# Ternary feed-forward block: levels as scaled halves, fourth powers for a third quad, new orders

**Profiler page.** The page is one execution under the profiler, slowest core; times in us unless marked ns, Lnnn a source line. Parts: engine busy times, 40 slices in busy tenths (PEclk is TensorE's granted clock), DMA queues, the critical chain, the costliest instruction groups (busy, mean ns, idle before and its releaser), DMA issues.

```text
span 59.4 us, 933 instructions; the slowest of 8 cores (58.7 to 59.4 us)
## 1 busy us (share of the span) xinstructions
PE 53.5 (90%) x319; PEld 41.2 (69%) x322; DVE 49.9 (84%) x98; ACT 43.5 (73%) x52; POOL 9.5 (16%) x23
## 2 busy tenths in 40 slices
PE   1999949999999999999999999999999999989800
PEld 0333439557689799989969497988998777778400
DVE  4349938889999999999999999998999967995630
ACT  5608430879899999999999999999999698700000
POOL 2999990000000000000000000000006000003100
PEclk9999999999999999999999999999999999999999
DMA  0693999999999999999991000000000990000054
GB/s 0 173 252 21 235 152 178 145 154 182 167 160 165 171 168 182 160 185 176 179 157 30 11 0 0 6 0 0 0 0 0 176 176 0 0 0 0 0 197 156
DMA packets 2740, 6.12 MB, mean 103 GB/s; under 512 B 304, under 2 KB 560, under 8 KB 2736
## 3 DMA queue, kind: packets, MB, share of 16 engines
q0 software_dynamic: 2016, 4.72, 50.1%
q1 hardware_dynamic: 720, 1.35, 7.7%
HBM read 9.21 MB, written 0.52 MB: 164 GB/s over the span
## 4 chain that ended last, share of the span: by engine, by line
ACT 34%; DMA 20%; PE 18%; issue 13%; DVE 9%; DVEq 0%; ACTq 0%; POOLq 0%
DMA w_raw<-w_all 12%; ACT w_tern L293 11%; DMA h<-h 8%; ACT z_relu L307 7%; PE acc_ps L669 7%; ACT h L314 7%; ACT h_hi L335 5%; PE mean_ps L602 4%; ACT h L331 3%; DVE w_diff L426 2%; ACT wt L300 2%; DVE h_lo L458 2%; PE acc_ps L677 2%; PE z_ps L689 2%; PE z_ps L618 2%
## 5 line engine op out<-in xcount | busy, mean ns | idle before, releaser
L293 ACT ACTIVATE w_tern<-w_diff 128x1024 int16<-128x1024 bf16 (+2 forms) x13 | 16.3, 1252 | 2.8 <-DVE w_diff L426 2.5
L618 PE MATMUL z_ps<-y_hi,wt 128*128 128x256 f32 x64 | 16.8, 299 | 0.0
L618 PE MATMUL z_ps<-y_lo,wt 128*128 128x256 f32 x64 | 15.7, 282 | 0.0
L618 PEld LDWEIGHTS z_ps<-y_hi,wt 128*128 128x128 f32 x64 | 12.2, 190 | 1.6 <-ACT wt L300 0.8
L618 PEld LDWEIGHTS z_ps<-y_lo,wt 128*128 128x128 f32 x64 | 12.2, 191 | 0.0
L426 DVE TENSOR_TENSOR w_diff<-w_raw,w_off 128x1024 int16<-128x1024 int16 (+2 forms) x13 | 10.4, 809 | 0.1
L300 ACT CAST wt<-w_tern 128x1024 fp32r<-128x1024 bf16 (+2 forms) x9 | 9.4, 1040 | 1.3 <-DVE w_tern L434 1.3
L602 PE MATMUL mean_ps<-w_abs,block_mean 128*128 128x256 bf16 (+2 forms) x50 | 8.9, 295 | 1.1 <-DVE w_abs L404 1.0
L655 PE MATMUL acc_ps<-wt,h_hi 128*128 128x512 f32 x24 | 9.8, 406 | 0.0
L655 PE MATMUL acc_ps<-wt,h_lo 128*128 128x512 f32 x24 | 9.4, 392 | 0.0
L677 PE MATMUL acc_ps<-warm 128*128 128x512 bf16 x19 | 7.6, 550 | 1.3 <-DVE warm L461 1.2
(11 more groups left out here) (59 smaller groups left out, 62.5 us busy)
## 6 DMA issues: line engine op xcount, KB each, us to landing
w_raw<-w_all POOLq DMA_DIRECT2D x4, 512.0 KB, 21.9
w_raw<-w_all POOLq DMA_DIRECT2D x7, 256.0 KB, 12.3
x_sb<-x SPq DMA_DIRECT2D x2, 256.0 KB, 5.2
h<-h POOLq DMA_DIRECT2D x1, 512.0 KB, 4.6
out<-x_sb SPq DMA_DIRECT2D x2, 256.0 KB, 2.1
small_sb<-small SPq DMA_DIRECT2D x1, 291.0 KB, 3.4
w_raw<-w_all POOLq DMA_DIRECT2D x2, 128.0 KB, 7.2
```

The source lines that it names most:

```text
L293: nc.scalar.activation(part(w_tern, c).bitcast(I16), part(w_diff, c).bitcast(BF16), ACT.Tanh, scale=DIGIT_SCALE).then_inc(digit_ready, 1)
L618: mm = nc.tensor.matmul(z_ps[:, q % 2, j * ROWS:(j + 1) * ROWS], fc_stationary(q, j, t), y[:, t, :], start=(t == 0 and y is y_hi), stop=(t ...
```

**Timings so far.**

| | before |
|---|---|
| median, lowest to highest | 61.32 us, 61.19 to 61.46 |
| profiled execution: its time, its span | 61.21 us, 59.4 us (cores 58.7 to 59.4) |
| granted TensorE clock | 0.99 to 1.0 on every core |
| busy PE, DVE, ACT, POOL | 53.5, 49.9, 43.5, 9.5 us |
| chain by engine | ACT 34%, DMA 20%, PE 18%, issue 13%, DVE 9% |

**Computes.**

```python
w = weights[subjects]; y = einsum('bct,bcd->bdt', x, w) + bias          # conditioning

def _ternary_weight(w, group_size):                                     # groups of 64
    wg = w.astype(bfloat16).reshape(-1, group_size)
    scale = clip(mean(abs(wg)), 1e-08)
    q = clip(round(wg / scale), -1.0, 1.0)
    return q * scale

h   = square(relu(y @ ternary(W_fc).T))          # 512 -> 2048
hn  = h * rsqrt(mean(square(h)) + eps)
out = x + hn @ ternary(W_proj).T                 # 2048 -> 512
```

**Change tried.** The level of a group is now kept as -512 times its half, straight from the means; the weight's bits minus the level's bits go to Tanh with a negative scale, and no second subtraction is needed. The factor 512 is taken back in the one-hot rows of the conditioning weights and bias and in the mean square. Quad 2's squares leave TensorE; ScalarE forms its fourth powers, and a second adding DMA, after the first, puts them onto quad 0. Its high part is a copy by VectorE. Chunk 5 becomes direct, chunk 9 gets 3 direct tiles (before 1), chunk 11 gets 2 (before 3). The orders of calls change on all three engines.

```diff
-LEVEL = 0x7BFF
+LIFT = 9
+LEVEL = 0x8000 - (LIFT << 7)
...
-DIRECT = {0: 1, 4: 2, 6: 2, 8: 2, 9: 1, 10: 1, 11: 3, 12: 2}
+DIRECT = {0: 1, 4: 2, 5: 2, 6: 2, 8: 2, 9: 3, 10: 1, 11: 2, 12: 2}
+HIGH_BY_VECTOR = (2,)
...
 # GpSimd
             pool.wait_ge(fourth_ready, 2)
             pool.dma_start(h[:, 0, :, :], h[:, 1, :, :], accum_op=ALU.add).then_inc(added, 16)
+            pool.wait_ge(fourth_ready, 3)
+            pool.wait_ge(added, 16)
+            pool.dma_start(h[:, 0, :, :], h[:, 2, :, :], accum_op=ALU.add).then_inc(added, 16)
...
 # ScalarE, from digit(9) on
-            digit(9)
-            square(2)
-            high(2)
-            widen(9)
-            relu(3)
-            digit(10)
-            square(3)
-            fourth(0)
-            widen(10)
-            fourth(1)
-            digit(11)
-            widen(11)
-            digit(12)
-            high(3)
-            widen(12)
+            digit(9)
+            fourth(0)
+            relu(2)
+            widen(9)
+            square(2)
+            digit(10)
+            relu(3)
+            fourth(1)
+            square(3)
+            widen(10)
+            digit(11)
+            fourth(2)
+            high(3)
+            widen(11)
+            digit(12)
+            widen(12)
...
 # VectorE
-                nc.vector.tensor_scalar(w_half[:, c, 0:n], mean_ps[:, 0:n], HALF_FLOOR, None,
-                                        ALU.max).then_inc(half_ready, 1)
-            def shift(c):
-                nc.vector.tensor_scalar(w_off[:, c % D_BUFS, 0:n], w_half[:, c, 0:n].bitcast(I16), LEVEL, None,
-                                        ALU.subtract).then_inc(off_ready, 1)
+                nc.vector.tensor_scalar(w_level[:, c, 0:n], mean_ps[:, 0:n], HALF_FLOOR, -2.0 ** LIFT, ALU.max,
+                                        ALU.mult).then_inc(level_ready, 1)
...
-                    dve.wait_ge(added, 16)
+                    dve.wait_ge(added, 32)
...
+            def high(q):
+                dve.wait_ge(h_ready, q + 1)
+                nc.vector.tensor_copy(h_hi[:, q, :, :], h[:, q, :, :]).then_inc(h_hi_copied, 1)
...
-            low(1)
-            difference(11)
-            difference(12)
-            scale_direct(10)
-            low(2)
-            scale(11)
-            scale_direct(11)
-            fold(0)
-            scale(12)
-            fold(1)
-            low(3)
-            scale_direct(12)
+            difference(10)
+            scale_direct(9)
+            low(1)
+            level(11)
+            absolute(12)
+            scale(10)
+            difference(11)
+            high(2)
+            low(2)
+            scale_direct(10)
+            level(12)
+            scale(11)
+            difference(12)
+            scale_direct(11)
+            low(3)
+            scale(12)
+            fold(0)
+            fold(1)
+            scale_direct(12)
...
 # TensorE
+            first_product(8, 0)
             means(11)
-            first_product(8, 0)
             first_product(8, 1)
-            squares(2, 2, first=True)
-            means(12)
-            squares(2, 3)
-            squares(2, 1)
             projection(9, 0)
             projection(9, 1)
-            squares(2, 0)
             projection(9, 2)
             projection(9, 3)
-            squares(3, 0)
-            squares(3, 2)
-            squares(3, 3)
+            means(12)
+            squares(3, 0, first=True)
             squares(3, 1)
             projection(10, 0)
             projection(10, 1)
             projection(10, 2)
+            squares(3, 3)
+            squares(3, 2)
             projection(10, 3)
```

More of the change, by code:

```diff
@@ L29 @@
 HALF_FLOOR = round(1e-8 * 2.0 ** 34) * 2.0 ** -35
-LEVEL = 0x7BFF
-LEVEL_VALUE = 255 * 2.0 ** 113
-NEXT_VALUE = 2.0 ** 121
-DIGIT_SCALE = math.atanh(0.5) / ((LEVEL_VALUE + NEXT_VALUE) / 2)
+LIFT = 9
+LEVEL = 0x8000 - (LIFT << 7)
+LEVEL_VALUE = 2.0 ** ((LEVEL >> 7) - 127)
+NEXT_VALUE = LEVEL_VALUE * (1 + 2.0 ** -7)
+DIGIT_SCALE = -math.atanh(0.5) / ((LEVEL_VALUE + NEXT_VALUE) / 2)
 CHUNKS = [
@@ L106, in build_adaln_ffn @@
         w_tern = sb("w_tern", [P, G_BUFS, QUAD], BF16)
-        w_half = sb("w_half", [P, NC, 512], BF16)
-        w_off = sb("w_off", [P, D_BUFS, 512], I16)
+        w_level = sb("w_level", [P, NC, 512], BF16)
         wt = sb("wt", [P, W_BUFS, QUAD], F32R)
@@ L178, in build_adaln_ffn @@
         mean_mm = sem("mean_mm")
-        half_ready = sem("half_ready")
-        off_ready = sem("off_ready")
+        level_ready = sem("level_ready")
         diff_ready = sem("diff_ready")
@@ L191, in build_adaln_ffn @@
         h_hi_ready = sem("h_hi_ready")
+        h_hi_copied = sem("h_hi_copied")
         h_lo_ready = sem("h_lo_ready")
@@ L210, in tiled, with level_of @@
             return ap.rearrange("p (t n) -> p t n", t=TILES)
-        def half_of(c, tiles=TILES):
+        def level_of(c, tiles=TILES):
             n = width(c)
-            return w_half[:, c, 0:n].unsqueeze(1).to_broadcast([P, tiles, n])
+            return w_level[:, c, 0:n].unsqueeze(1).to_broadcast([P, tiles, n])
         def all_direct(c):
@@ L228, in tiles_to_widen, with highs_by_scalar @@
             return TILES - DIRECT.get(c, 0) if c >= FC_CHUNKS else TILES
+        def highs_by_scalar(q):
+            return len([p for p in range(q + 1) if p not in HIGH_BY_VECTOR])
         def wait_final(eng, c):
@@ L305, in relu @@
                     act.wait_ge(h_ready, q)
-                    act.wait_ge(h_hi_ready, q)
+                    act.wait_ge(h_hi_ready, highs_by_scalar(q - 1))
                 nc.scalar.activation(z_relu[:, :], z_ps[:, q % 2, :], ACT.Relu).then_inc(relu_done, 1)
@@ L357, in _ @@
             digit(0)
+            digit(1)
             y_high(0)
-            digit(1)
             y_high(1)
@@ L364, in _ @@
             widen(1)
+            digit(3)
             widen(2)
-            digit(3)
             digit(4)
             widen(3)
+            digit(5)
             relu(0)
-            digit(5)
+            square(0)
+            digit(6)
             high(0)
-            square(0)
-            widen(5)
-            digit(6)
+            digit(7)
+            digit(8)
             relu(1)
-            digit(7)
+            widen(7)
             square(1)
             high(1)
-            widen(7)
-            digit(8)
+            digit(9)
+            fourth(0)
             relu(2)
-            digit(9)
+            widen(9)
             square(2)
-            high(2)
-            widen(9)
+            digit(10)
             relu(3)
-            digit(10)
+            fourth(1)
             square(3)
-            fourth(0)
             widen(10)
-            fourth(1)
             digit(11)
+            fourth(2)
+            high(3)
             widen(11)
             digit(12)
-            high(3)
             widen(12)
@@ L405, in absolute, with level @@
                                         ALU.bitwise_and).then_inc(abs_ready, 1)
-            def half(c):
+            def level(c):
                 dve.wait_ge(mean_mm, c + 1)
                 n = width(c)
-                nc.vector.tensor_scalar(w_half[:, c, 0:n], mean_ps[:, 0:n], HALF_FLOOR, None,
-                                        ALU.max).then_inc(half_ready, 1)
-            def shift(c):
[L414 to L417, removed]
-                nc.vector.tensor_scalar(w_off[:, c % D_BUFS, 0:n], w_half[:, c, 0:n].bitcast(I16), LEVEL, None,
-                                        ALU.subtract).then_inc(off_ready, 1)
+                nc.vector.tensor_scalar(w_level[:, c, 0:n], mean_ps[:, 0:n], HALF_FLOOR, -2.0 ** LIFT, ALU.max,
+                                        ALU.mult).then_inc(level_ready, 1)
             def difference(c):
-                dve.wait_ge(off_ready, c + 1)
+                dve.wait_ge(level_ready, c + 1)
                 if c >= D_BUFS:
                     dve.wait_ge(digit_ready, c - D_BUFS + 1)
-                n = width(c)
                 nc.vector.tensor_tensor(tiled(part(w_diff, c)), tiled(raw(c)).bitcast(I16),
-                                        w_off[:, c % D_BUFS, 0:n].unsqueeze(1).to_broadcast([P, TILES, n]),
-                                        ALU.subtract).then_inc(diff_ready, 1)
+                                        level_of(c).bitcast(I16), ALU.subtract).then_inc(diff_ready, 1)
             def scale(c):
@@ L433, in scale @@
                 t = tiled(part(w_tern, c))[:, 0:n, :]
-                nc.vector.tensor_tensor(t, t.bitcast(I16), half_of(c, n), ALU.mult).then_inc(scaled, 1)
+                nc.vector.tensor_tensor(t, t.bitcast(I16), level_of(c, n), ALU.mult).then_inc(scaled, 1)
             def scale_direct(c):
@@ L440, in scale_direct @@
                 digits = tiled(part(w_tern, c).bitcast(I16))
-                nc.vector.tensor_tensor(tiled(final_of(c))[:, n:, :], digits[:, n:, :], half_of(c, TILES - n),
```

(87 more changed lines are left out.)

**Effect.** Change in run time: -2.2%.

| | kernel before | changed kernel |
|---|---|---|
| median, lowest to highest | 61.41 us (10 runs), 61.13 to 62.25 | 60.09 us (11 runs), 59.79 to 61.24 |
| ratio, 95% interval | | 0.9783, 0.9749 to 0.9817 |
| span of the profiled execution, all cores | 58.7 to 59.4 us | 57.3 to 58.3 us |
| first matmul of the first product to the end of the last projection, median and range of the 8 cores | 42.00 us (41.97 to 42.05) | 40.50 us (40.42 to 40.69) |
| of it, the first product (core 2 of both) | 21.86 us | 21.78 us |

The change is worth 1.3 us, and the interval of the ratio reaches to both sides of 2%. In some executions of every kernel one die runs slower, and the ratios leave these out.

What follows compares the result with a forecast made beforehand. TensorE was taken to bound the kernel, with VectorE and ScalarE almost as full. Of 1.7 to 2.1 us possible, about 1.0 was gained, the rest lost waiting for the DMA: 61.3 - 1.0 = 60.3 us, 8 in 10 between 59.4 and 61.4.

Steps and rivals of the forecast that it cites:

- The squares: TensorE loses quad 2's squares, taken to cost as much as quad 3's four calls: 1.70 us.
- The remainder out of the last projection's way: Quad 3's remainder goes ahead of the folds; before, the last projection started when it came, with about 0.4 us TensorE idle.
- nothing else in the way: Bound for TensorE's lost squares plus the earlier remainder, without other waits: the end comes 1.7 to 2.1 us earlier.
- VectorE's balance: VectorE loses 13 subtractions, about 2.5 us; gains direct products, about 1.6 us (0.5 less in scaling), and a 0.6-1.1 us copy.
- the time of quad 2's remainder: On VectorE, its end moves from 46.38 to about 43.8 us; beyond 45.5 us the kernel would end at 62.0 us.
- the wait for the second DMA: DMA lands about 49.5 us, folds take 1.1 us; sum over fourth powers starts at 50.8 us, TensorE ready at 49.7.
- the possible 2.1: Upper end of the 1.7 to 2.1 us gain at the kernel's end, before any waiting for the DMA.
- The rival of a VectorE-bound kernel: Posed with the follow-up runs: VectorE bounds the kernel and the gain is that of the missing subtractions; no chance given.

**Why the forecast of the mechanism held, and where its size was off.**

**The main cause.** The time fell from 61.41 to 60.09 us (ratio 0.9783) because TensorE's queue ahead of the last projection lost quad 2's squares, and because VectorE's queue was put in another order: quad 3's remainder, for which the last projection also waits, and a scaling no longer stand behind or between the two folds, which wait for the adding DMA. From the first matmul of the first product to the end of the last projection the kernel before took 42.00 us and the changed one 40.50 us (medians of the cores; this is the stretch named below). With the squares put back and the second DMA taken out, all else as changed, it took 41.50 us; with the remainder and the scaling put back behind and between the folds, 41.63 us. Undoing either takes back 1.0 to 1.1 of the 1.5 us, so together they are worth more than the 0.4 and 0.5 us that are left when one is missing. Both undone in one kernel was not run, nor were the other moved calls and the larger direct products one by one.

**The squares.** The forecast took 1.7 us for them. In a run of 24 passes one takes 0.108 us, which gives that for 16; but taking them out shortened TensorE's queue by less. From the first product's start to the sum over fourth powers it was 37.2 us before and 35.77 us without squares and without the second DMA, 1.4 us less; in time, with quad 2's squares put back the kernel took 61.25 us and without squares or second DMA for that quad 59.87 us, on one chip. The trace shows where 0.26 us went: the first eight passes of quad 3 took 1.07 us up to the next projection, and the next eight 0.81 us. That projection also waits for ScalarE's widening of chunk 10, which ended at about 41.7 us where TensorE would have gone on at 41.62 us. That this wait is the cause is read from the timelines; no run isolates it.

```profile
40.26 1.48 ACT L309 CAST wt<-w_tern 128x1536 fp32r<-128x1536 bf16 x1
```

**The remainder out of the last projection's way.** The forecast counted about 0.4 us of TensorE's idle time. Before, the last projection began 0.84 to 0.91 us after the start of the sum over fourth powers; after, 0.47 us, and 0.36 us where nothing was waited for. Right in size as a step from the kernel before, 0.4 to 0.5 us. That the order around the folds is worth 1.1 to 1.2 us once the rest of the change is in was not seen (0.7 us of it the remainder's, 0.5 us the scaling's): the second DMA then holds the folds, and whatever is queued behind them on VectorE. Without a second DMA and with this order, the end came 1.89 us earlier than before, within the 1.7 to 2.1 us that the forecast gave with nothing else in the way.

**VectorE's balance and the time of quad 2's remainder.** The forecast put its end at 43.8 us, with a copy of 0.6 to 1.1 us in front. The copy took 0.69 us and the remainder ended at 43.29 us, on a core whose first product began 0.3 us later than the one that the forecast was worked out for: 0.8 us earlier than forecast. The balance itself was the right thing to look at. With 13 subtractions of 0.19 to 0.39 us put back into the changed kernel it took 63.17 us, 1.6% more than the kernel before on that chip, and the chain that ended last ran through VectorE for 42% of the span instead of 4%. The Trainium skill, in VectorE: DVE Perf Modes, the section on the perf-mode tier table, has a one-source copy of float32 in SBUF at twice the rate of a two-operand operation. Here the trace agrees nearly: the subtraction of 128x1024 took 1.22 us and the copy of the same size 0.69 us, a factor of 1.8.

**The failed step: the wait for the second DMA.** The forecast said that TensorE would be ready for the sum over fourth powers at 49.7 us and get it at 50.8 us, and so took 1.1 us off the possible 2.1. The run without that DMA puts its price at 0.39 us. TensorE was ready at 50.25 us (worked out from the 35.77 us of that run) and got it at 50.63 us, or 49.96 and 50.34 us in the forecast's frame, whose core began 0.29 us earlier. So the sum could start 0.46 us earlier than forecast, and TensorE was ready 0.26 us later. The forecast's path to the DMA was quad 2's remainder, then its fourth power. But the remainder, 0.8 us ahead of the forecast, no longer set the pace: the fourth power started directly behind ScalarE's digit of chunk 11, which ended at 43.35 us, 0.06 us behind the remainder, and its own end was 0.6 us ahead of the forecast. The DMA started 0.33 us later and took 4.57 us, 4.55 us before; the folds took 1.2 us. Of the 0.46 us, 0.2 us was in the forecast's own addition, as 49.5 and 1.1 us make 50.6 and not 50.8. Hence 1.5 us gained in the stretch in place of 1.0 us; in the time, 1.3 us. That the forecast time of 60.3 us came within 0.2 us is in part luck: a wait taken 0.7 us too long was partly made up by squares taken 0.3 us too dear, and the time gained 0.2 us less than the stretch.

**The rival of a VectorE-bound kernel** is ruled out in its simple form, since with the squares back TensorE reaches the sum when it did before, although 13 subtractions are gone, and 13 subtractions fewer in the old order leave the wait before the last projection as it was, 0.28 us against 0.24 us. But the new levels alone did bring the old kernel to a ratio of 0.9868 (0.9811 to 0.9925), more than was expected of them, by a first product of 21.2 instead of 21.9 us on core 2: ScalarE's digits waited 0.45 us less for VectorE. The changed kernel's first product takes 21.8 us again. That its VectorE spends the gain on work moved there is argued from the timelines; no run shows which piece.

**What to carry to other kernels.**

Where an engine's step waits for several things, write down when each of them is ready, in one frame of time, before pricing the removal of one: here, before the change, the folds, TensorE's queue and the remainder were ready at 51.06, 51.40 and 52.19 us, and the squares, 1.4 us of the queue, were worth 0.4 us with the remainder behind the folds and 1.0 us with it ahead of them. On an engine that works in order, put what does not depend on a slow transfer ahead of what waits for it: putting one remainder and one scaling ahead of two folds, with nothing else changed, was worth 1.1 to 1.2 us. When cores start at different times, compare a stretch with fixed ends on every core and not the total.

**What the runs showed of the hardware.**

- A DMA that adds 512 KB within SBUF took 4.5 to 4.6 us in every profile, before and after, first or second of its kind, beside little other DMA traffic.
- In one execution of the changed kernel the cores began the first product between 13.34 and 14.48 us, while the stretch from there took 40.42 to 40.69 us on all of them. In part this is the arrival of the first weights: core 1 waited 0.71 us for them and began on them at 8.22 us, core 5 began at 7.52 us. Whether that also makes the 0.5 us or more by which two runs of one kernel differ is not shown.
